# A selective-scan tower: du and a split term on GpSimd, the skip term as a diagonal matmul, three states per phase multiplied token-major on ScalarE

### What is the reference?

```python
# the reference, cut to what matters; 16 states n, 128 features d, 1024 tokens l
Bm = h_in @ W_B + b_B                      # (l, 16)
Cm = h_in @ W_C + b_C
dt = softplus(h_in @ W_dt + b_dt)          # (l, 128)
a  = exp(dt[..., None] * A)
u  = (dt * h_in)[..., None] * Bm[:, :, None, :]
h[l] = a[l] * h[l - 1] + u[l]              # the scan, for every d and n
y  = einsum("bln,bldn->bld", Cm, h) + D_skip * h_in
y  = gelu(y) @ W_mix + b_mix
y  = (y - mean(y)) / sqrt(var(y) + 1e-5) * ln_g + ln_b
h_in = h_in + y
```

### What was edited?

- du = dt * h_in is made on GpSimd (`input_step`) in place of VectorE for phases 1 to 3; phase 0 keeps it on VectorE.
- The last of the three split terms of B is made on GpSimd (`last_part`) for phases 1 to 3.
- D_skip * h_in is added to y by TensorE with a diagonal matrix (`dskip`) in place of a ScalarE product and a GpSimd addition per phase.
- In units 3, 7 and 11 (`TURNED`) TensorE transposes du once per phase (`turn_du`), ScalarE copies it and weighs it by B per token in eight 128x128 pieces (`weigh_by_b`), and TensorE transposes the pieces back into PSUM (`turn_u`), where the scan reads u. The spread and the VectorE product of these units go.
- The ring of broadcast C tiles has 10 slots in place of 12.
- The positions of the pieces change: gelu, centring and root on ScalarE from units 4, 6, 8 to 6, 8, 10; B and C from 12 to 13; softplus from 15 to 14; on VectorE dt from 14 to 13; and others, in the diff.

```diff
-    CR = NS - 4
+    CR = NS - 6
     POOLED = (5, 9, 13)
-    SPREAD = [n for n in range(NS) if n not in POOLED]
+    TURNED = (3, 7, 11)
+    SPREAD = [n for n in range(NS) if n not in POOLED + TURNED]
...
-        SKIP_UNIT = 2
-        PE_POST = (7, 7, 10, 10)
-        PE_PREP = (18, 19, 22, 23)
-        ACT_POST = (4, 6, 8)
-        ACT_PREP = (12, 13, 15)
-        DVE_POST = (7, 8)
-        DVE_PREP = (11, 12, 14)
+        PE_POST = (7, 7, 11, 11)
+        PE_PREP = (18, 18, 19, 19)
+        PE_TURN = (24, 29)
+        ACT_POST = (6, 8, 10)
+        ACT_PREP = (13, 13, 14, 15)
+        DVE_POST = (8, 8)
+        DVE_PREP = (11, 13)
+        POOL_PREP = (11, 13)
         PE_ROUTER = (21, 31, 31)
-        ACT_ROUTER = (14, 14)
+        ACT_ROUTER = (15, 15)
...
# GpSimd
-            def add_skip(p):
-                pool.wait_ge(skip_ready, p + 1)
-                pool.wait_ge(g_ready, H_RING + NS * p + SKIP_UNIT + 1)
-                slot_ = g_ring[:, SKIP_UNIT % GU, :]
-                v.tensor_tensor(slot_, slot_, bc[:, :], ALU.add).then_inc(skip_added, 1)
+            def last_part(p):
+                pool.wait_ge(split_second, p + 1)
+                pool.wait_ge(g_ready, H_RING + NS * (p - 1) + POOL_PREP[0] + 1)
+                v.tensor_tensor(split[p % 2][64:96, 0:HALF], rest[64:96, 0:HALF], part[64:96, 0:HALF], ALU.subtract)\
+                    .then_inc(split_ready, 1)
+                pool.wait_ge(split_ready, 2 * (p + 1))
+
+            def input_step(p):
+                pool.wait_ge(dt_sum, p + 1)
+                v.tensor_tensor(du[:, p % 2, :], dt[:, p % 2, :], h_in(p), ALU.mult).then_inc(dt_ready, 1)
...
# ScalarE
-            def skip(p):
-                act.wait_ge(c_stored, 32 * (p + 1))
-                act.wait_ge(split_ready, 2 * (p + 1))
-                v.activation(bc[:, :], h_in(p), ACT.Copy, scale=cols[:, 1, p // NSEQ:p // NSEQ + 1])\
-                    .then_inc(skip_ready, 1)
+            def copy_btok(p):
+                act.wait_ge(btok_psum, p + 1)
+                v.activation(btok[:, p % 2, :, :].rearrange("p c n -> p (c n)"),
+                             two_banks(p)[:, 0:TPG * NSPLIT * NS], ACT.Copy).then_inc(btok_ready, 1)
+
+            def copy_duT(p):
+                act.wait_ge(duT_psum, p + 1)
+                act.wait_ge(zeroed, 16 * 2)
+                v.activation(duT[:, :, :].rearrange("p c d -> p (c d)"), two_banks(p), ACT.Copy).then_inc(duT_ready, 1)
+
+            def weigh_by_b(p, n):
+                k = turned_before(p, n)
+                act.wait_ge(duT_ready, p + 1)
+                act.wait_ge(btok_ready, p + 1)
+                if k >= 2:
+                    p2, i2 = divmod(k - 2, len(TURNED))
+                    act.wait_ge(b_ready, spread_to(NS * p2 + TURNED[i2]))
+                for c in range(NSPLIT * TPG):
+                    h, q = divmod(c, TPG)
+                    last = v.activation(token_u[k % 2][:, c, :], duT[:, c, :], ACT.Copy,
+                                        scale=btok[:, p % 2, q, NS * h + n:NS * h + n + 1])
+                last.then_inc(token_u_ready, 1)
...
                     v.activation(a_, dt[:, p % 2, :], ACT.Exp, scale=negA[:, p // NSEQ, n:n + 1]).then_inc(a_ready, 1)
+                    if n == 1:
+                        copy_duT(p)
+                    if n in TURNED:
+                        weigh_by_b(p, n)
                     for piece in pieces.get(n, []):
                         piece()
...
# VectorE, step_size
-                own.link(v.tensor_tensor(dt[:, p % 2, :], work[:, 0, :], work[:, 1, :], ALU.add))
-                v.tensor_tensor(du[:, p % 2, :], dt[:, p % 2, :], h_in(p), ALU.mult).then_inc(dt_ready, 1)
+                v.tensor_tensor(dt[:, p % 2, :], work[:, 0, :], work[:, 1, :], ALU.add)\
+                    .then_inc(dt_sum, 1)
+                if p == 0:
+                    dve.wait_ge(dt_sum, 1)
+                    v.tensor_tensor(du[:, p, :], dt[:, p, :], h_in(p), ALU.mult).then_inc(dt_ready, 1)
...
-                    for n, piece in zip(DVE_PREP, (first_rest, second_rest, step_size)):
+                    for n, piece in zip(DVE_PREP, (first_rest, step_size)):
...
# TensorE
+            def turn_b(p):
+                pe.wait_ge(bc_ready, 2 * p + 1)
+                pe.wait_ge(relu_done, p + 1)
+                for q in range(TPG):
+                    last = v.transpose(two_banks(p)[:, q * NSPLIT * NS:(q + 1) * NSPLIT * NS],
+                                       bc[0:NSPLIT * NS, q * P:(q + 1) * P], ident[0:NSPLIT * NS, 0:NSPLIT * NS])
+                last.then_inc(btok_psum, 1)
+
+            def turn_du(p):
+                pe.wait_ge(btok_ready, p + 1)
+                pe.wait_ge(dt_ready, p + 1)
+                for c in range(NSPLIT * TPG):
+                    last = v.transpose(two_banks(p)[:, c * P:(c + 1) * P], du[:, p % 2, c * P:(c + 1) * P], ident[:, :])
+                last.then_inc(duT_psum, 1)
+
+            def turn_u(p, n):
+                pe.wait_ge(scanned, A_RING + NS * p + n - 1)
+                k = turned_before(p, n)
+                pe.wait_ge(token_u_ready, k + 1)
+                for c in range(NSPLIT * TPG):
+                    last = v.transpose(bank(2 * (n % 2), 2)[:, c * P:(c + 1) * P], token_u[k % 2][:, c, :], ident[:, :])
+                last.then_inc(b_ready, 1)
...
             def add_y(p, n):
                 if n == 0:
-                    pe.wait_ge(dt_parts, p + 1)
+                    pe.wait_ge(duT_ready, p + 1)
                 pe.wait_ge(g_ready, H_RING + NS * p + n + 1)
-                if n == SKIP_UNIT:
-                    pe.wait_ge(skip_added, p + 1)
                 wide(two_banks(p), ident[:, :], g_ring[:, n % GU, :], n == 0, n == NS - 1).then_inc(y_added, 1)
+                if n == 0:
+                    pe.wait_ge(dskip_ready, 1)
+                    wide(two_banks(p), dskip[:, p // NSEQ, :], h_in(p), False, False)
```

More of the change, by code:

```diff
@@ L108, in tower_kernel @@
         negA = sb("negA", [P, NL, NS])
+        dskip = sb("dskip", [P, NL, P])
+        btok = sb("btok", [P, 2, TPG, NSPLIT * NS])
         wbc = sb("wbc", [P, NL, NSPLIT, P])
@@ L172, in tower_kernel @@
         pool_u = [big[:, CR + i, :] for i in range(len(POOLED))]
+        token_u = [big[:, CR + len(POOLED) + i, :].rearrange("p (c d) -> p c d", d=D) for i in range(2)]
+        duT = big[:, CR + len(POOLED) + 2, :].rearrange("p (c d) -> p c d", d=D)
         hid = [flat[:, o3 + i * FC * CAP:o3 + (i + 1) * FC * CAP].rearrange("p (f c) -> p f c", f=FC) for i in range(2)]
@@ L203, in tower_kernel @@
          dt_psum, relu_done, dt_parts, dt_ready, bc_psum, bc_ready, c_stored, split_first, split_second, split_ready,
-         b_ready, a_ready, skip_ready, skip_added, u_done, scanned, g_ready, y_added, y_ready, gelu_done, mixed, squared, centred, var_psum,
+         b_ready, a_ready, u_done, scanned, g_ready, y_added, y_ready, gelu_done, mixed, squared, centred, var_psum,
          rstd_psum, z_psum, h_next, bdec_added, dec_psum, tok_done, var2_ready, rstd2_ready, origin_ready, z2_ready,
@@ L213, in tower_kernel @@
             dt_psum relu_done dt_parts dt_ready bc_psum bc_ready c_stored split_first split_second split_ready
-            b_ready a_ready skip_ready skip_added u_done scanned g_ready y_added y_ready gelu_done mixed squared centred var_psum
+            b_ready a_ready u_done scanned g_ready y_added y_ready gelu_done mixed squared centred var_psum
             rstd_psum z_psum h_next bdec_added dec_psum tok_done var2_ready rstd2_ready origin_ready z2_ready
@@ L225, in tower_kernel @@
         b_in = [sem(f"b_in{i}") for i in range(len(POOLED))]
-        pool_u_ready = sem("pool_u_ready")
+        pool_u_ready, dskip_ready, dt_sum = sem("pool_u_ready"), sem("dskip_ready"), sem("dt_sum")
+        btok_psum, btok_ready = sem("btok_psum"), sem("btok_ready")
+        duT_psum, duT_ready, token_u_ready = sem("duT_psum"), sem("duT_ready"), sem("token_u_ready")
         got = [sem(f"got{g}") for g in range(NG)]
@@ L271, in products_to, with turned_before, spread_to @@
             return NU * p + sum(1 for m in SPREAD if m <= n)
+        def turned_before(p, n):
+            return len(TURNED) * p + TURNED.index(n)
+        def spread_to(u):
+            p, n = divmod(u, NS)
+            return (NS - len(POOLED)) * p + sum(1 for m in range(n + 1) if m not in POOLED)
         def pooled_before(p, n):
@@ L472, in _ @@
                         step_product(POOLED.index(n + 3))
-                    if n == SKIP_UNIT + 1:
-                        add_skip(p)
+                    if p + 1 < NPH and n == POOL_PREP[0]:
+                        last_part(p + 1)
+                    if p + 1 < NPH and n == POOL_PREP[1]:
+                        input_step(p + 1)
             pool.wait_ge(g_ready, H_RING + NS * NPH)
@@ L514, in _ @@
             v.activation(negA[:, :, :], negA[:, :, :], ACT.Copy, scale=-1.0).then_inc(negA_ready, 1)
+            act.wait_ge(ident_ready, 1)
```

(26 more changed lines are left out.)

### What did one profiled run look like?

How to read it: one execution, slowest core, us unless ns; L and a number is a source line. 1 busy time by engine, 2 the same in 40 slices (tenths; PEclk the granted TensorE clock), 3 DMA queues, 4 the chain that set the end, 5 groups by cost and what they waited for, 6 DMA issues and landing times.

```text
span 481.3 us, 4113 instructions
## 1 busy us (share of the span) xinstructions
PE 318.6 (66%) x1128; PEld 169.5 (35%) x1128; DVE 344.0 (71%) x611; ACT 184.6 (38%) x240; POOL 307.0 (64%) x204
## 2 busy tenths in 40 slices
PE   0299543788489686797858976784400899999900
PEld 0155211233124232232322423342400588778700
DVE  6677769899999999999999899679660122231115
ACT  1024583348328383383832832044110232333102
POOL 5769505999469895798947987325775044554432
PEclk9999875799889997998967989789555699999975
DMA  4503569907963079820797200020111143443035
GB/s 97 100 11 150 248 146 307 373 13 209 310 235 87 0 183 287 283 87 0 185 313 254 90 0 0 0 88 29 56 41 44 33 124 90 122 123 96 17 108 160
DMA packets 41465, 61.36 MB, mean 127 GB/s; under 512 B 7730, under 2 KB 17515, under 8 KB 41190
## 3 DMA queue, kind: packets, MB, share of 16 engines
q1 hardware_dynamic: 38630, 56.58, 38.5%
q0 software_dynamic: 2816, 4.57, 3.3%
HBM read 51.30 MB, written 11.08 MB: 130 GB/s over the span
## 4 chain that ended last, share of the span: by engine, by line
DVE 36%; PE 22%; issue 18%; POOL 7%; DMA 7%; ACT 6%; SPq 1%; DVEq 0%; POOLq 0%; PEldq 0%; ACTq 0%
PE ps L1044 21%; DVE h_ring L976 19%; DVE ps L963 5%; POOL x_rows L485 4%; DMA big<-in_W 3%; POOL big L421 2%; ACT a_ring L660 2%; DVE tok L785 1%; DVE h_ring L1031 1%; DMA a_ring<-y_tok 1%; DVE split L829 1%; ACT ps L660 1%; ACT L603 1%; DVE ps L835 1%; DVE du L937 1%
## 5 line engine op out<-in xcount | busy, mean ns | idle before, releaser
L461 POOL TENSOR_TENSOR g_ring<-h_ring,big 128x1024 f32<-128x1024 f32 x64 | 153.7, 2414 | 73.0 <-DVE h_ring L976 47.2
L1044 PE MATMUL ps<-g_ring,ident 128*128 128x512 f32 x256 | 138.6, 674 | 0.9 <-POOL g_ring L461 0.6
L976 DVE TENSOR_TENSOR_SCAN h_ring<-a_ring,ps 128x1024 f32<-128x1024 f32 x52 | 116.9, 2274 | 7.2 <-issue 6.8
L1044 PE MATMUL ps<-split,sel 96*128 96x512 bf16 (+1 forms) x136 | 47.0, 413 | 64.4 <-DVE h_ring L976 60.7
L1044 PE MATMUL ps<-big 128*128 128x128 f32 (+1 forms) x448 | 76.3, 328 | 3.5 <-DMA big<-in_W 1.3
L1044 PEld LDWEIGHTS ps<-g_ring,ident 128*128 128x128 f32 x256 | 55.0, 217 | 58.8 <-issue 51.9
L497 POOL DMA_INDIRECT y_tok<-big,dest_i x40 | 38.9, 972 | 54.2 <-DVE big L1014 43.5
L660 ACT ACTIVATE a_ring<-dt,negA 128x1024 f32<-128x1024 f32 x52 | 56.9, 1138 | 33.4 <-DVE du L937 21.7
L1044 PEld LDWEIGHTS ps<-big 128*128 128x128 f32 x448 | 60.2, 195 | 17.1 <-issue 6.3
L963 DVE TENSOR_TENSOR ps<-du,ps 128x1024 f32<-128x1024 f32 x52 | 62.0, 1213 | 1.7 <-PE ps L1044 1.5
L681 ACT ACTIVATE big<-ps,b_sb 128x640 f32<-128x640 f32 x32 | 25.4, 795 | 75.5 <-PE ps L1044 75.5
(11 more groups left out here) (167 smaller groups left out, 354.3 us busy)
## 6 DMA issues: line engine op xcount, KB each, us to landing
big<-c_dram SPq DMA_DIRECT2D x64, 512.0 KB, 8.9
big<-b_dram SPq DMA_DIRECT2D x24, 256.0 KB, 8.9
big<-in_W SPq DMA_DIRECT2D x16, 256.0 KB, 3.2
x_rows<-big SPq DMA_DIRECT2D x1, 2600.0 KB, 9.6
big<-x_rows SPq DMA_DIRECT2D x8, 325.0 KB, 3.2
y_tok<-big SPq DMA_DIRECT2D x1, 2048.0 KB, 14.0
a_ring<-y_tok SPq DMA_DIRECT2D x8, 256.0 KB, 4.7
out<-h_ring SPq DMA_DIRECT2D x4, 256.0 KB, 2.5
```

Of the source, the lines that this page charges most:

```text
L461: v.tensor_tensor(g_ring[:, n % GU, :], h_ring[:, n % GU, :], big[:, u % CR, :], ALU.mult)\
L976: v.tensor_tensor_scan(h_ring[:, n % GU, :], a_, u_, 0.0, ALU.mult, ALU.add).then_inc(scanned, 1)
L1044: return v.matmul(out_ap, lhsT, rhs, start=start, stop=stop)
```

### How long did it take before?

| What | Value |
|---|---|
| Time, median of 3 (lowest to highest) | 484.32 us (483.00 to 485.27) |
| The profiled execution: its own time, its span | 483.07 us, 481.3 us |
| Busy over the span: VectorE, TensorE, GpSimd, ScalarE | 344.0, 318.6, 307.0, 184.6 us |
| Window 120 to 200 us (80 us): VectorE, GpSimd, TensorE, ScalarE busy | 79.03, 59.14, 58.11, 39.40 us |
| Window 200 to 280 us (80 us): the same | 77.35, 66.87, 64.75, 46.00 us |
| Granted TensorE clock (share of full), 176 to 184, 184 to 192, 192 to 200 us | 0.95, 0.71, 0.91 |
| The dt addition that ends the preparation of a phase starts at | 122.52 and 182.95 us |

### What did the forecast say?

VectorE was taken to bound the scan phases. 29.2 us leave it; waits of 6 us per preparation and 4 per phase end, three times, give back 30, plus 1 to 2 per phase for clock: 488 us, range 474 to 496.

### Did it help?

Run time went up by 1.6%.

| | before | after |
|---|---|---|
| Median, measured side by side (lowest to highest) | 483.66 us (480.84 to 485.27) | 490.81 us (489.34 to 491.73) |
| Ratio, 95% interval | | 1.0158 (1.0122 to 1.0194) |
| Span of the profiled execution | 481.3 us | 489.2 us |
| VectorE busy in the span | 344.0 us | 323.9 us |
| End of scan 11 of phase 0; of scan 3 of phase 1 | 109.90; 142.94 us | 106.08; 143.88 us |

The kernel became 1.6% slower although VectorE, which bounds the scan phases, has 20 us less to do.

A forecast was written before the change was run, and what follows sets the result against it.

The forecast's parts named there:

- The wait behind scan 11: Preparation, three times: VectorE waits 2.5 us because ScalarE makes B and C only behind exp 13, which starts when scan 11 ends.
- Unit 12 behind the projection: Preparation: TensorE's dt projection waits for the copies of B and C, with unit 12's spread behind it: about 1.7 us more.
- du now queues behind GpSimd's products, and its transposes delay the second spread of the next phase: about 1.: Preparation: du, now on GpSimd, queues there, and its transposes on TensorE delay the next phase's second spread: about 1 us.
- The dt sum may also still wait for a GpSimd operation, as du seems to: about 1.: Preparation: VectorE's dt addition may still wait for a GpSimd operation: about 1 us.
- The preparation: Making the next phase's inputs, three times: waits behind scan 11, before unit 12, for du and its transposes, dt sum; 6 us.
- Phase ends: Three times: late gelu delays unit 6's spread about 1.3 us, weighings before centring delay unit 8's about 2.5; sum 4 us.
- The clock, 1 to 2 us a phase: TensorE's new pauses should lower its granted clock, costing 1 to 2 us in each of three phases.
- The other side: Waits overlap, only about 4 us of preparation wait stays per phase; 17 us saved, 467 us; faster by over 0.5% 0.32.

### Why was the prediction right, and where its terms were off?

The forecast was 488 us, slower; measured were 490.81 (ratio 1.0158). Its thesis was that the 29.2 us that leave VectorE come back as waits, because every engine runs its list in order: 6 us in each preparation of a phase, 4 at each phase end, and 1 to 2 for TensorE's clock, three times. That is what happened. By its own terms (30 and 3 to 6 for 29.2) the sum was 488 to 491 us, and it named the lower end.

**Main cause of the outcome.** The change moved two pieces at once: ScalarE's copy of B and C from behind the exp of unit 12 to behind that of unit 13, which must wait for scan 11, and TensorE's dt projection, which waits for this copy, from behind the spread of unit 12 to in front of it. With the copy alone moved back the changed kernel took 480.62 us (ratio 0.9928 to the kernel before); with the projection alone moved back it took 481.42 us (0.9924). Each of them gives back more than the 1.6% lost. The late copy alone, put into the old kernel, cost only 0.5% (486.44 us). So the kernel is slower only with the two together; what both moved back would give was not run, and so how far their costs overlap stays open. The rest of the change is a gain: without the token-major units the changed kernel took 499.75 us, with du back on VectorE 502.27 us.

**The wait behind scan 11.** Forecast 2.5 us a phase, summed from an exp of 1.12 and two copies of 0.69 and 0.67; measured 2.42 in each of three phases.

**Unit 12 behind the projection.** Forecast 1.7 us; measured 1.96, 1.65 and 1.19. Right in place. But the early projection costs more than this wait. With it alone moved back, 4.8 us before unit 12 went, 3.9 before the second product of the next phases and 3.3 in the dt additions, against 4.2 us of new waits. In the first phase TensorE stood for 3.4 us, and its granted clock was 0.73 from 106.1 to 112.5 us. GpSimd's products, which need ring slots that TensorE's sums have emptied, waited 31.7 us for it in all, where they had waited 3.5; what that costs is not shown by itself.

**"du now queues behind GpSimd's products, and its transposes delay the second spread of the next phase: about 1."** Half right, and too small: 2.6 us a phase. The lateness of du was not it. In the first of the three du was done at 125.98 us, and TensorE, which had stood for 4.96 us until scan 14 ended, began at 126.07 with other work; only in the second did VectorE wait for du at all, 0.23 us. With du back on VectorE the waits stayed (3.5, 2.0 and 2.6 us). It was TensorE's queue: the spread, a sum y and the transposes of du, in the first case at a clock of 0.61, before the second spread. The transposes were rightly named: without the token-major units the waits were 1.83, 0.78 and 0.72 us for 3.43, 1.61 and 2.51.

**"The dt sum may also still wait for a GpSimd operation, as du seems to: about 1."** It did: 2.75 us on average for 1.20, so 1.5 more. The subtraction of B's first term did so as well (1.73 for 0.93), which was not foreseen. The preparation comes to 2.4 + 1.6 + 2.5 + 1.5 + 0.8 = 8.8 us a phase in place of 6.

**Phase ends.** Forecast 1.3 before unit 6, because gelu comes late, and 2.5 before unit 8, because eight weighings stand before the centring; measured 1.50 and 2.08. The weighing was guessed at 2.8 us and took 2.43. Both mechanisms held: the mix waited last for gelu, and the variance for the centring. Not named was that the four skip matmuls (1.88 us) stand before the mix as well; they were through 0.49 us before gelu, so an earlier gelu alone could have gained no more than that. With gelu earlier and the skip matmuls later the wait went, 2.06 us before unit 8 stayed, since ScalarE's weighing of unit 7 then held TensorE up, and the kernel took 488.75 us. The forecast also charged the whole 4 us to the change, where the old kernel had lost 0.4 to 1.9 us before scan 5 by itself.

**The clock, 1 to 2 us a phase.** Not a term of its own in the trace: it is inside the longer projection (3.47 for 1.88 us) and the longer queue at the start of a phase.

**Luck in the total.** The preparation was 2.8 us a phase too small. The old waits that went (3.9 us in all), 0.4 us a phase too much at the phase ends and the clock, which was counted apart, took about as much back. That the twelve products save 13.0 us and not their length, and the longer scans, were in no term.

**The other side.** The strongest rival was that the waits overlap, only some 4 us a phase stay, and the kernel takes 467 us. For that a held-up VectorE would have had to let the others catch up. The waits of 1.50 and 2.08 us at the phase ends came back nearly the same in all three phases instead, whatever wait stood ahead of them: the chain there begins at ScalarE's exp of unit 5, which itself had waited 5.27 us for VectorE's scan 3 (in the first of the three), and so comes late when VectorE does.

### What carries over to other kernels?

When work moves off the bounding engine, write down for each piece that is moved with it what it waits for and what stands behind it in its own engine's order; two positions of which each alone leaves a kernel fast can be costly together, as the 10 us here that hung on either one of two numbers. Then try undoing the positions one at a time before judging the offload: here the offload was worth its price (480.62 us with one position undone, 484.11 before the change), and the placement hid it. The busy share says little of it: VectorE had 20 us less to do and the kernel took 7 us more.

### What did the runs show of the hardware?

- A VectorE operation with both inputs in SBUF and a GpSimd tensor operation hold each other up, and the later one pays. In the kernel before, the dt addition began at 122.52 and took 1.20 us; the GpSimd product that began 0.21 us behind it took 3.18 us in place of 2.36. In the changed kernel GpSimd began at 118.04 and the addition at 118.12: it took 3.35 us. VectorE's products, with one input in PSUM, took 1.20 to 1.23 us either way. The Trainium skill, page "SBUF — State Buffer", section "SBUF: two separate sides", says that the two engines share one pair of ports, which the one that starts first holds for its whole instruction, and counts VectorE operations with two SBUF inputs in. By that rule the trace agrees: a GpSimd product of 2.35 us from 118.04 ends at 120.39, and the addition ended at 121.47, 1.08 us later.
- So a wait can pay for part of itself: in the old kernel with the late copy, VectorE waited 7.3 us more, and 3.4 of them came back, since it now began its operations with two SBUF inputs ahead of GpSimd's: the split term at 116.74 us took 0.68 (1.59 before), and GpSimd's product, begun at 116.84, took 2.81 us in place of 2.36.
- TensorE's granted clock was 0.73 and 0.61 (of 2.4 GHz, so partly at the lower level of 1.2) in the two stretches that began behind pauses of 3.4 and 5.0 us, and 1.00 from 133.8 to 158.9 us. Four matmuls of a sum y took 3.62 us in the low stretch, 1.88 in the high one.
- Eight 128x128 activations with a scale per partition took 2.43 us in a row, 0.30 each, though one by itself is 387 ns. The Trainium skill, page "ScalarE: Activation LUTs", section "What ACT_TABLE_LOAD costs", says that activations back to back overlap by about 93 ns. An estimate from that, 387 less 93, is 294 ns, and the trace agrees.
